# The front of a fused two-expert-layer block: another order of SyncE's loads, the last chunk's moments between slots, and scatters in four parts

## The diff under test

SyncE: the first half of chunk 0 is asked for ahead of the router's weights; the four eager `w2` loads move ahead of chunk 2, the parameters and chunk 3; the fill of the unused rows of the first layer's regions (`empty_rows(0)`) moves from behind chunk 1 to behind all other loads of the front; and the rows of the first slots and the weights of slots 1 and 2 alternate, where the rows of four slots used to come first. GpSimd's scatters no longer wait for the fill; SyncE waits for it instead, ahead of the first rows of each later stage. VectorE: the moments of chunk 3 leave the front and stand beside slots 0 and 2. Chunk 2 is chosen beside slot 1 (it was slot 0), chunk 3 beside slot 4 (it was in the second half of slot 2). A chunk's scatters are four parts of two, at positions of their own, so the scatters of chunk 2 spread over slots 1 to 3 with the stores of results between them. ScalarE takes the exponentials of chunk 1 ahead of the second half of chunk 2. Many positions of later work move by a fraction of a slot or more.

```diff
-R_CHOOSE = [[None, None, 1, 120], [1417, 1872, 2304, 2736]]
-R_RANKS = [[None, None, 192, 576], [5808, 7681, 9360, 11112]]
-R_COUNTS = [[None, None, 432, 864], [6048, 7944, 9528, 11232]]
-R_MOMENTS = [[1392, 1393], [1824, 1828], [2257, 2259], [2616, 2688]]
-R_SCATTER = [[[None, None], [None, None], [24, 25], [96, 97]], [[744, 745], [1008, 1009], [1176, 1177], [1392,
-    1393]]]
-TABLE_PARTS = [[[None, None, None, None, None, None], [217, 240, 264, 336, 337, None]], [[1514, 1609, 1658, 1659,
...
+R_CHOOSE = [[None, None, 48, 192], [1417, 1848, 2328, 2688]]
+R_RANKS = [[None, None, 336, 912], [5808, 7680, 9456, 10968]]
+R_COUNTS = [[None, None, 408, 984], [6048, 7682, 9601, 11040]]
+R_MOMENTS = [[[None, None], [None, None], [None, None], [1, 97]], [[1392, 1393], [1753, 1801], [2258, 2280], [2592,
+    2616]]]
+R_SCATTER = [[[None, None, None, None], [None, None, None, None], [24, 48, 49, 72], [96, 120, 121, 144]], [[744,
+    745, 746, 768], [1008, 1009, 1010, 1011], [1176, 1200, 1201, 1202], [1368, 1369, 1370, 1392]]]
+TABLE_PARTS = [[[None, None, None, None, None, None], [241, 312, 336, 360, 361, None]], [[1514, 1584, 1586, 1588,
...
@@ next_rows (SyncE)
                 if i in FIRST[p]:
 
                     s = FIRST[p].index(i)
+                    if (p, s) != (0, 0):
+
+                        sp.wait_ge(s_fill[p], 16)
                     sp.wait_ge(s_tab, tables_at(p, s))
@@ SyncE, front
+            load_x(0, 0, (0,))
             sp.dma_start(wr[:, :].rearrange("p (k e) -> p k e", k=KD),
                          router_w.rearrange("(k p) e -> p k e", p=P)).then_inc(s_rt, 16)
             sp.dma_start(rb_all[:, :], router_b[None, :].to_broadcast([P, E])).then_inc(s_rt, 16)
-            load_x(0, 0)
+            load_x(0, 0, range(1, NB))
             load_x(0, 1)
-            sp.wait_ge(s_c2, 1)
-            empty_rows(0)
+            for e in range(EAGER):
+                second_weights(e)
             load_x(0, 2)
-            second_weights(0)
             load_parameters()
             load_x(0, 3)
-            for e in range(1, EAGER):
-                second_weights(e)
+
             sp.wait_ge(s_tab, 1)
             slot_weights(0, 0)
-            for i in range(RING - 1):
-                next_rows(0, i)
             sp.wait_ge(s_order, 1)
+            second_weights_by_use(0)
             for i in range(1, W1S):
-                second_weights_by_use(i - 1)
+                for k in range(2 * i - 2, min(2 * i, RING - 1)):
+                    next_rows(0, k)
                 slot_weights(0, i)
-            for k in range(W1S - 1, LATER):
+                second_weights_by_use(i)
+            for k in range(W1S, LATER):
                 second_weights_by_use(k)
+            empty_rows(0)
@@ route (GpSimd)
-            def route(f, c, b):
+            def route(f, c, part):
 
                 pool.wait_ge(s_ds[f], c + 1)
-                pool.wait_ge(s_fill[f], 16)
-                for j in range(TPC):
-                    t = (b * NC + c) * TPC + j
+                for k in range(2 * part, 2 * part + 2):
+                    t = (k // TPC * NC + c) * TPC + k % TPC
                     g.indirect_dma_start(
@@ VectorE, front
             order_of_use()
+            centre_down()
             tables(0, 0, 5)
-            centre_down()
-            for c in range(HC, NC):
-                for b in range(NB):
-                    moments(R1, c, b)
+            for b in range(NB):
+                moments(R1, 2, b)
             norm(0, 0)
             norm(0, 1)
@@ ScalarE, front
-            for part in range(2):
-                keep(R1, 2, part)
+            keep(R1, 2, 0)
             exponentials(0, 1)
+            keep(R1, 2, 1)
             keep_logits(R1, 2)
```

More of the change, by code:

```diff
@@ L22 @@
 SUB = 24
[L23 to L48, removed]
-R_CHOOSE = [[None, None, 1, 120], [1417, 1872, 2304, 2736]]
-R_EXP = [[None, None, 48, 144], [1464, 1924, 2329, 2760]]
-R_RANKS = [[None, None, 192, 576], [5808, 7681, 9360, 11112]]
@@ L52 @@
-R_PLACE = [[None, None, 72, 192], [1488, 1969, 2352, 2784]]
-R_COUNTS = [[None, None, 432, 864], [6048, 7944, 9528, 11232]]
-R_KEEP_COUNTS = [[None, None, 96, 216], [1513, 1971, 2377, 2808]]
-R_TURN_LOGITS = [5568, 7440, 9073, 10560]
-R_MOMENTS = [[1392, 1393], [1824, 1828], [2257, 2259], [2616, 2688]]
-R_SCATTER = [[[None, None], [None, None], [24, 25], [96, 97]], [[744, 745], [1008, 1009], [1176, 1177], [1392,
-    1393]]]
-TABLE_PARTS = [[[None, None, None, None, None, None], [217, 240, 264, 336, 337, None]], [[1514, 1609, 1658, 1659,
-    1660, 1704], [2041, 2064, 2066, 2067, 2137, 2138], [2400, 2425, 2473, 2474, 2475, 2520], [2809, 2832, 2833,
-    2834, 2835, None]]]
+LN_POW = [480, 624, 816, 1012]
@@ new lines @@
+LN_WIDE = [1008, 1276, 1680, 2021]
+LN_LOGITS = [4080, 5137, 6720, 8136]
+LN_KEEP_LOGITS = [1032, 1277, 1704, 2042]
+DOWN = [4081, 5138, 6721, 8138]
+KEEP_DOWN = [1033, 1278, 1706, 2044]
+LN_MOMENTS = [[984, 985], [1272, 1273], [1656, 1657], [2017, 2018]]
+LN_TRANSPOSE = [[3984, 4032], [5065, 5089], [6624, 6626], [7944, 8088]]
+LN_KEEP = [[984, 1008], [1273, 1275], [1656, 1658], [1993, 2040]]
+UP = [[5448, 5520], [6913, 7008], [8642, 8904], [10320, 10392]]
+ADD = [[1368, 1370], [1728, 1800], [2208, 2256], [2569, 2593]]
@@ new lines @@
+SPREAD = [[4082, 5139, 6722, 8140], [4608, 5664, 7250, 8905], [5136, 6432, 8139, 9648]]
+RESCALE = [[1009, 1278, 1684, 2023], [1152, 1416, 1824, 2257], [1275, 1587, 2022, 2403]]
+TAP = [[1034, 1279, 1707, 2046], [1176, 1416, 1922, 2280], [1276, 1610, 2045, 2424]]
+CONVOLVE = [[1032, 1296, 1704, 2064], [1153, 1464, 1872, 2259], [1277, 1632, 2040, 2424]]
+GATES = [[4224, 5232, 6912, 8304], [4776, 5952, 7681, 9168], [5160, 6625, 8256, 9840]]
+TANH = [[1056, 1321, 1752, 2088], [1177, 1488, 1924, 2281], [1280, 1657, 2064, 2472]]
@@ new lines @@
+GATE_INPUT = [[1080, 1344, 1752, 2112], [1200, 1512, 1970, 2304], [1297, 1681, 2067, 2496]]
+ROOT = [[1080, 1369, 1753, 2136], [1224, 1512, 1992, 2328], [1320, 1705, 2089, 2520]]
+SCAN = [[1104, 1369, 1776, 2136], [1248, 1560, 2016, 2352], [1320, 1683, 2113, 2544]]
+PROJECT = [[4512, 5544, 7200, 8641], [5064, 6336, 8112, 9552], [5376, 6816, 8592, 10248]]
+SQUARES = [[1128, 1370, 1920, 2162], [1272, 1608, 2041, 2377], [1322, 1708, 2160, 2592]]
+NORMS = [[4560, 5569, 7248, 8643], [5088, 6384, 8137, 9600], [5424, 6864, 8640, 10296]]
@@ new lines @@
+RMS_ROOT = [[1129, 1392, 1921, 2163], [1274, 1609, 2043, 2400], [1368, 1709, 2161, 2593]]
+INVERSE = [[1128, 1394, 1802, 2209], [1274, 1585, 2020, 2400], [1345, 1705, 2160, 2568]]
+R_POW = [[None, None, 0, 73], [696, 888, 1128, 1320]]
+R_CHOOSE = [[None, None, 48, 192], [1417, 1848, 2328, 2688]]
+R_EXP = [[None, None, 72, 216], [1464, 1923, 2376, 2736]]
+R_RANKS = [[None, None, 336, 912], [5808, 7680, 9456, 10968]]
+R_PLACE = [[None, None, 72, 216], [1488, 1873, 2376, 2736]]
+R_COUNTS = [[None, None, 408, 984], [6048, 7682, 9601, 11040]]
@@ new lines @@
+R_KEEP_COUNTS = [[None, None, 96, 240], [1513, 1968, 2401, 2760]]
+R_TURN_LOGITS = [5568, 7249, 9072, 10488]
+R_MOMENTS = [[[None, None], [None, None], [None, None], [1, 97]], [[1392, 1393], [1753, 1801], [2258, 2280], [2592,
[3 more added lines that the diff above has]
+TABLE_PARTS = [[[None, None, None, None, None, None], [241, 312, 336, 360, 361, None]], [[1514, 1584, 1586, 1588,
+    1658, 1682], [1969, 1971, 2019, 2065, 2066, 2088], [2402, 2448, 2449, 2450, 2451, 2520], [2761, 2784, 2785,
+    2786, 2787, None]]]
@@ L62 @@
 LAYER_COLUMNS = 0
 EXP_LOG_A = 0
-LOG_SIGMOID = 48
+LOG_SIGMOID = 2
 def macaron_block(nc, h, down_w, up_w, conv_w, conv_b, gate_r_w, gate_r_b, gate_i_w, gate_i_b, log_a, out_w, norm_w,
@@ L428, in load_parameters, with load_x @@
                 assert n_par[0] == N_PAR, n_par[0]
-            def load_x(stage, c):
+            def load_x(stage, c, sequences=range(NB)):
                 src = x_in if stage == 0 else x_mid
-                for b in range(NB):
+                for b in sequences:
                     t0 = (b * NC + c) * TPC
@@ L638, in beside @@
                                 powers(m, c)
-                            for b in range(NB):
-                                if k == R_SCATTER[f][c][b]:
-                                    route(f, c, b)
+                            for part in range(NJ // 2):
+                                if k == R_SCATTER[f][c][part]:
+                                    route(f, c, part)
             def first_pass():
@@ L680, in _ @@
             for c in range(HC):
-                for b in range(NB):
-                    route(0, c, b)
+                for part in range(NJ // 2):
+                    route(0, c, part)
             first_pass()
@@ L1093, in beside @@
                                 add_recurrence(c, part)
-                            if k == R_MOMENTS[c][part]:
-                                moments(R2, c, part)
+                            for f, m in ((0, R1), (1, R2)):
```

(2 more changed lines are left out.)

## The computation

```python
def ffn(x, Wr, br, ln_g, ln_b, W1, b1, W2, b2):        # E=8, D=256, F=1024
    p = softmax(x @ Wr + br); gate = max(p); idx = argmax(p)
    xn = (x - mean(x)) * rsqrt(var(x) + 1e-5) * ln_g + ln_b
    return gate * (relu(xn @ W1[idx] + b1[idx]) @ W2[idx] + b2[idx])

x = x + 0.5 * ffn(layernorm(x), ...)
x = x + recurrence(layernorm(x), ...)   # down-projection, 3 gated layers with a scan, up-projection
x = x + 0.5 * ffn(layernorm(x), ...)
```

## Baseline

| | before |
|---|---|
| median of 3 runs | 730.43 us (730.18 to 730.56) |
| profiled execution: own time, span | 731.67 us, 729.8 us |
| mean granted TensorE clock (1.00 is full) | 0.941 |
| PE busy (TensorE's matmuls) | 673.5 us, 92% |
| DVE (VectorE) busy | 409.8 us, 56% |
| ACT (ScalarE) busy | 264.3 us, 36% |
| POOL (GpSimd) busy | 173.3 us, 24% |
| chain that ended last: PE, DVE, issue, DMA | 80%, 8%, 4%, 2% |

### Its profile

The page is one execution under the profiler, slowest core; times in us unless marked ns, Lnnn a source line. Parts: engine busy times, 40 slices in busy tenths (PEclk is TensorE's granted clock), DMA queues, the critical chain, the costliest instruction groups (busy, mean ns, idle before and its releaser), DMA issues.

```text
span 729.8 us, 15311 instructions
## 1 busy us (share of the span) xinstructions
PE 673.5 (92%) x4350; PEld 588.8 (81%) x4350; DVE 409.8 (56%) x1427; ACT 264.3 (36%) x630; POOL 173.3 (24%) x178
## 2 busy tenths in 40 slices
PE   5758699899999999999997898999999989999993
PEld 4448699799988877889785776988889979999992
DVE  6584375333346567775868785976667433333330
ACT  3223122222244458253652664354422313222220
POOL 4551452111121111224212410232124211111111
PEclk8559899999999999999999898999999999999998
DMA  8879665565664462346424405355436565444530
GB/s 261 276 275 353 254 204 196 184 192 202 203 211 133 152 196 80 95 137 228 158 61 181 168 23 209 132 162 175 167 126 206 174 210 177 166 149 148 189 106 14
DMA packets 59919, 126.51 MB, mean 173 GB/s; under 512 B 8105, under 2 KB 36660, under 8 KB 59700
## 3 DMA queue, kind: packets, MB, share of 16 engines
q1 hardware_dynamic: 53204, 108.50, 45.2%
q0 software_dynamic: 6624, 16.92, 6.2%
HBM read 106.36 MB, written 20.35 MB: 174 GB/s over the span
## 4 chain that ended last, share of the span: by engine, by line
PE 80%; DVE 8%; issue 4%; DVEq 3%; DMA 2%; ACT 2%; SPq 1%; POOL 1%; ACTq 0%; POOLq 0%
PE bank L1631 33%; PE bank L1645 32%; PE bank L1546 3%; PE bank L1618 2%; DVE st L717 2%; PE bank L1486 1%; PE bank L1551 1%; DMA pay<-routed_rows 1%; PE bank L1577 1%; PE bank L1556 1%; PE bank L1538 1%; PE bank L1501 1%; PE bank L1566 1%; PE bank L1514 1%; DVEq L393 1%
## 5 line engine op out<-in xcount | busy, mean ns | idle before, releaser
L1631 PE MATMUL bank<-mn_t,w 128*128 128x128 f32 x2368 | 286.6, 278 | 2.6 <-issue 2.3
L1631 PEld LDWEIGHTS bank<-mn_t,w 128*128 128x128 f32 x2368 | 278.6, 195 | 7.8 <-issue 7.2
L1645 PE MATMUL bank<-w,act_t 128*128 x1184 | 277.7, 386 | 3.4 <-issue 1.9
L1645 PEld LDWEIGHTS bank<-w,act_t 128*128 128x128 f32 x1184 | 221.4, 193 | 38.5 <-issue 11.0
L1367 ACT ACTIVATE mn_t<-bank,vec 128x128 f32<-128x128 f32 x152 | 61.4, 455 | 235.5 <-PE bank L1618 235.2
L1136 DVE TENSOR_SCALAR act_t<-bank,vec 128x128 f32<-128x128 f32 x296 | 83.5, 344 | 105.7 <-PE bank L1631 95.3
L1377 ACT ACTIVATE act_t<-bank,vec 128x128 f32<-128x128 f32 x296 | 85.0, 368 | 84.7 <-PE bank L1631 84.2
L1143 DVE TENSOR_TENSOR y_b<-bank,b_all 128x256 f32<-128x256 f32 x74 | 31.4, 424 | 111.1 <-PE bank L1645 102.1
L625 POOL DMA_INDIRECT x_middle<-res,pay x37 | 39.1, 1057 | 212.7 <-DVE res L1149 211.5
L625 POOL DMA_INDIRECT out_x<-res,pay x37 | 36.4, 983 | 221.3 <-DVE res L1149 220.7
L616 POOL DMA_INDIRECT routed_rows<-rows,dest x64 | 64.8, 1013 | 53.7 <-DVE dest L817 36.4
(11 more groups left out here) (211 smaller groups left out, 457.0 us busy)
## 6 DMA issues: line engine op xcount, KB each, us to landing
w<-in_L_ffn_W SPq DMA_DIRECT2D x82, 1024.0 KB, 5.3
pay<-routed_rows SPq DMA_DIRECT2D x78, 130.0 KB, 2.1
rows<-in_L_attn_h SPq DMA_DIRECT2D x8, 512.0 KB, 7.2
rows<-x_middle SPq DMA_DIRECT2D x8, 512.0 KB, 5.4
routed_rows<-fill SPq DMA_DIRECT2D x2, 1040.0 KB, 9.2
b_all<-in_L_ffn_b SPq DMA_DIRECT2D x1, 1024.0 KB
routed_rows<-rows,dest POOLq DMA_INDIRECT x64, 4.4
x_middle<-res,pay POOLq DMA_INDIRECT x37, 3.0
```

Source lines behind the costliest of these rows:

```text
L1631: last = t.matmul(b_hid[half][:, c % 4 * P:(c % 4 + 1) * P], w1[i % W1S][:, k * F + c * P:k * F + (c + 1) * P], mn_t[p][i % 2][:, k * P:(k ...
L1645: last = t.matmul(b_out[i % 2], act_t[i % 2][:, c * P:(c + 1) * P], w2[:, ds(eb * (WE // FC) + c * D, D)], start=c == 0, stop=c == FC - 1)
```

## Forecast, written ahead of the run

TensorE was taken as nearly always busy from the first slots, so losses in the front stay lost. Gains of 3 + 2 + 3 us less 1 made 7 us, so 723.4 us, range 717.5 to 728.5.

## Timing with the edit

New time over old: 1.0083, so slower.

| | before | after |
|---|---|---|
| median | 730.66 us (14 runs, 728.60 to 733.23) | 737.55 us (14 runs, 732.60 to 744.55) |
| ratio to before, 95% interval | | 1.0083 (1.0058 to 1.0108) |
| profiled execution: own time, span | 731.67 us, 729.8 us | 739.55 us, 737.8 us |
| PE busy, idle share of the span | 673.5 us, 8% | 680.8 us, 8% |

The kernel became 0.8% slower, where 7 us less was forecast. (Of the 35 later slices of PE's busy tenths before, 29 have a 9, not 30 as the text above says.) TensorE does the same 4350 matmuls in 7.3 us more of busy time, so most of the 8.0 us between the two spans is slower matmuls and not longer waits. The ratios here come from fast executions only, so they are not exactly the quotients of the medians.

A forecast was written before the change was run, and what follows sets the result against it.

The forecast's parts named there:

- Other small shifts: Unspecified small effects, counted with later-arriving rows of chunk 2 as a loss of about 1 us against the gains.
- chunk 2's late rows: In the front, chunk 2's rows arrive later behind 4 MB of weights; part of a loss of about 1 us.
- The start: Before the first slot: less VectorE work, chunk 0 asked for sooner and earlier scatters were together to gain 3 us.
- Slot 1's wait for its weights: At slot 1, the 2.3 us wait for its first weights was to go, gaining 2 us.
- The hole before slot 3: Before slot 3, the fifth slot's rows land 9.1 us after the request; this was to stay, moving with the start.
- the 3 us behind it: Behind that hole, the 3.75 us wait for chunk 3's sums and some slow clock were to go, gaining 3 us.
- The rival named: Chunk 2's late rows delay transposes, chunk 1's ranks and scatters by 3 us; slot 9's tables stall SyncE: 733 us; slower 0.08.

## Afterwards

### Why the prediction was wrong

The main cause of the slower time is one place in the order of VectorE's side work, late in the kernel. The change renumbered the positions of the recurrence and of the second router, and at the border of the two layers it put the convolution of chunk 2 behind the choice of experts for chunk 1. With this single position put back the kernel took 732.2 us, 1.0015 of before (0.9993 to 1.0036), where the changed one took 737.55 us, 1.0083 (1.0058 to 1.0108). With the turning of the last chunk's router logits also put back in front of the last stage, it took 731.0 us, 1.0001 (0.9975 to 1.0027). The rest of the change, the new front included, stood unchanged in both.

The forecast of 723.4 us missed by 14.1 us, on two counts of like size. The front was to give 3 + 2 + 3 us, less 1 for small shifts, and gave nothing that can be resolved: with the new front and the old late positions the kernel took 731.57 us, 1.0013 of before (0.9990 to 1.0037). And the late positions, which the forecast put at a part of that 1 us, cost the 5 to 7 us by which the kernel became slower.

The prediction's steps:

- **"Other small shifts", about 1 us together with chunk 2's late rows: this is the step that turned the sign.** The prediction took the renumbered lists for noise and looked only at the front. The new late positions on the old front took 736.23 us, 1.0065 of before (1.0025 to 1.0106); the new front with the old late positions took 731.57 us, 1.0013 (0.9990 to 1.0037). The profile before showed how exposed the place was: from 395 to 405 us TensorE is busy for only 3.9 us at a mean granted clock of 0.67, and the convolution and the choice of experts release it in turn, after waits of 2.27 and 2.29 us. With no slot's products beside them, swapping these two on VectorE is a change of the critical path. The seven slots over the border took 4.0 us longer than before, 0.6 of them idle time of TensorE and 3.4 slower matmuls; how the swap makes the matmuls slower is not shown.
- **The start, 3 us sooner, from chunk 3's moments leaving VectorE, chunk 0 asked for earlier and the eager weights out of the queues by 42 us: missed.** The first slot began at 52.76 us against 52.49; in all six traces with the new order of loads it began at 52.2 to 53.6 us, in the two with the old one at 50.2 and 52.5. That the removed moments would show only until the rows land was right (VectorE idles 5.1 us there). But the scatters did not come sooner: the last one before the first slot came 2.2 us later (41.73 and 43.89 us; 42.2 to 43.9 in the six traces, 40.7 and 41.7 in the two). Asking for half of chunk 0 first let TensorE start on it 0.7 us earlier and then left it waiting 0.99 us for the other half; and its early matmuls ran slower, as the last section shows. The first slots' rows were still asked for 6.2 us after the last scatter's issue (7.1 before), 0.8 us less and not 1 to 2; and as this interval is 6.2 to 6.8 us in the six traces and 6.6 and 7.1 in the two, even that is hardly clear of the spread.
- **Slot 1's wait for its weights, 2 us: gone, but replaced.** The third slot's rows now came behind 2 MB of weights in SyncE's order, and VectorE waited 7.9 us for them ahead of 5.1 us of side work and of activating slot 0. TensorE was idle for 1.83, 2.10 and 2.01 us between 60.3 and 70.0 us. With all four slots' rows asked for first, that wait was 0.65 us and the fourth slot's input was transposed 8.0 us sooner, at 67.5 us and not 75.5.
- **The hole before slot 3, which was to stay and move with the start, and the 3 us behind it (the wait of 3.75 us for chunk 3's sums and its slow clock): half right.** The hole, a wait for the fifth slot's rows, closed, as the fifth slot's rows were no longer late for slots that had themselves been delayed; with all four slots' rows asked for first it came back (9.55 us). The 3.75 us and the slow products behind them went (32 products in 3.74 us, where 24 had taken 4.71), but a wait for chunk 3's sums came back as 1.85 us at 98 us. The losses in the front moved about between slots and nearly cancelled: at the eleventh slot's input (137.8 us) the changed kernel is 1.3 us behind, less than the 4.2 us between the traces that share its front. "DMA: Bandwidth & Descriptors" of the Trainium skill, in Queues, rings and completion order, says that on each DMA engine the descriptors of a queue are consumed in the order of the ring; the two waits for the third slot's rows agree with it, 7.9 us behind two loads of 1 MB and 0.65 us without them.
- **The rival named, 733 us, by chunk 2's rows late by 3 us and a stall of the tables at slot 9:** TensorE waited 0.48 us for these rows at 25 us, and 1.52, 1.53 and 2.35 us in three other traces with the new order of loads, so a part of this rival is real and belongs to the start that did not come sooner. At the stage change of slot 9 TensorE waits the same 1.55 us in both traces. The kernel became slower, as this rival had it, but for the most part not by this way: with the new front alone it took 731.57 us.

How much of the 5.4 us between the changed kernel and the one with the single position back is order, and how much is clock, is settled only in part. In the traces the stretch of seven slots over the border (84.3 us in the changed kernel) got 2.7 us shorter: 2.2 us less idle time of TensorE (7.7 to 5.6 us) and 0.5 us less busy time. The stretch of ten slots behind it got 5.3 us shorter (111.8 to 106.5) with the same idle time (2.5 and 2.6 us). The first products of a stage in it, in the changed kernel and then with the convolution back (TensorE's timeline):

```profile
450.20 1.46 PE L1555 MATMUL bank<-rec,rec_t 128*128 128x512 f32 x2 [0.46 <-DVE rec L1051]
...
455.78 6.25 PE L1649 MATMUL bank<-w,act_t 128*128 x16
```

```profile
445.08 1.12 PE L1555 MATMUL bank<-rec,rec_t 128*128 128x512 f32 x2 [0.48 <-DVE rec L1051]
...
448.63 3.62 PE L1649 MATMUL bank<-w,act_t 128*128 x16
```

And TensorE's granted clock there (window in us, its length, busy time and count of each engine, then PEclk, DMA share, GB/s), again changed kernel first:

```profile
456.00:462.00 6.00, 6.00 (x18) 4.77 (x18) 0.00 (x0) 0.81 (x2) 0.00 (x0) 0.57 0.07 22
```

```profile
448.00:452.00 4.00, 4.00 (x23) 3.62 (x23) 0.01 (x1) 1.07 (x3) 0.12 (x1) 1.00 0.25 70
```

The same 16 products behind the same short gaps took 6.25 us at a mean granted clock of 0.57 (near the lower level, 1.2 GHz) and 3.62 us at 1.00 (2.4 GHz). The kernel before was slow in this place too (5.31 us, in a stretch of 111.0 us), so this part is not a cost of the change by itself: it is a place where the clock falls in some executions and not in others. The section A second HAM failure mode: psum-queue depth-cycling of "TensorE: Matmul & The Clock Gate" in the Trainium skill says of another kernel that frequent short idles between groups of matmuls, there from its use of PSUM, make the clock swing between its levels. The rows agree with it: the gaps ahead of the fall were of 0.40 and 0.46 us. It also fits the spread: the changed kernel's runs lie 12 us apart, those with the one position back 6 us. Both traces with the convolution back (alone, and with the logits' position) have a mean granted clock of 1.00 in these ten slots, which take 106.5 and 105.9 us; the other six have 0.95 to 0.98 and 108.5 to 111.8 us. That speaks for the order making the fall rarer, but two executions do not show it, and the one with the single position back took 729.56 us, 2.6 us under the median of its kernel. How the median's 5.4 us divide between waits and clock stays open; that putting this one position back gives them is what the runs show.

### What to carry to other kernels

When a change renumbers positions in a schedule, compare the order of each engine's instructions over the whole kernel, not only in the part that the change is named for; a swap where no product ran beside it cost microseconds here. What a swap costs beside a full slot was not measured by itself. Look in the profile for the stretches where the bounding engine is open (stage changes, layer borders) and treat the order of side work there as critical path. Ask for the small transfer that the next engine blocks on ahead of the large ones of the same queue (a wait of 0.65 us and not 7.9), though here the total did not show it (737.67 us against 737.55); and when a visible hole is closed, check what the freed slot waits for next. A trace of one execution is good for the order and the releaser of a wait; a difference of 1 or 2 us between two traces needs the medians, or several traces, behind it.

### What the runs showed of the hardware

- The mean granted clock of a stretch can be 1.00 because the record of the clock has no entry there. The first router product over chunk 0 took, before and after the change:

```profile
10.46 1.06 PE L1501 MATMUL bank<-xn_t,wr_c 128*32 128x512 f32 x8 [0.43 <-DVE wr_c L748]
```

```profile
11.26 1.94 PE L1505 MATMUL bank<-xn_t,wr_c 128*32 128x512 f32 x8 [0.35 <-DVE wr_c L752]
```

  It was 1.06 us in both kernels with the old order of loads, and 1.94 us in all six with the new one, where the first transposes started 0.7 us sooner and, in five of the six, in two pieces with a wait of 0.27 to 1.62 us between them. The two lengths are those of the two levels of the clock (2.4 and 1.2 GHz): before the change the record has a rise to 1.00 at 9.4 us, ahead of the product of 1.06 us, and a fall to 0.50 at 12.8 us, and the same product over chunk 1, at 18.00 us, took 1.93 us. In three of the traces with the new order (with the old late positions, with the convolution put back, and with the logits' position put back too) the record's first entry is a rise to 1.00 at 17.9 to 19.8 us: the product over chunk 0 took 1.94 us ahead of it and the one over chunk 1 1.07 us behind it. In the profile after the change the first entry is a rise at 58.3 us. The granted clock of 1.00 for its first 50 us is therefore no measurement, and its transposes there take 421 ns each or more, which is also their median before the change, where the record says 0.50 from 20 to 50 us. So with the new order of loads TensorE's clock rose later, by some 7 us or more (the other kernel with the old order has its rise at 10.5 us). Why it did is not shown: the transposes in two pieces are one reading, but the one trace without the break, with the four slots' rows first, has 1.94 us as well.
- The same waits are paid for with slower products in some executions and not in others, and in one place or another of the same schedule. The changed kernel and the one with only the convolution back have the same waits ahead of 16 products at two places, near 530 to 547 us and near 592 to 609 us (idle for 1.55 or 1.56 us and then for 0.47 us). The changed kernel takes 5.40 us for the 16 products in the first place, as shown above, and full pace in the second:

```profile
605.56 3.72 PE L1649 MATMUL bank<-w,act_t 128*128 x16 [0.47 <-issue]
```

  With the convolution back it is the other way round:

```profile
531.73 3.72 PE L1649 MATMUL bank<-w,act_t 128*128 x16 [0.47 <-issue]
...
593.79 5.40 PE L1649 MATMUL bank<-w,act_t 128*128 x16 [0.47 <-issue]
```

  The mean granted clock was 0.72 from 541 to 547 us and 1.00 from 605 to 610 us in the first of these traces, and 1.00 from 531 to 536 us and 0.66 from 594 to 599 us in the second. Both paid 1.7 us once. A shorter wait came ahead of a lower clock too: at the border of the layers in the changed kernel TensorE waited 0.18 and 1.01 us, and the 16 products behind took 5.33 us, with a granted clock of 0.50 from 393 to 396 us.
